# The next image's group norm and convolution in one stage with this image's attention and FFN

### Which function is being tuned?

```python
# layer 0, per image
g = group_norm(x, 32 groups)                       # mean and variance over the whole image
xz = g @ in_proj_w.T; xh, z = split(xz)            # 192 channels each
xc = silu(depthwise_conv3x3(xh) + conv_b)
# four sequences (two diagonal orders, each both ways); delta, B, C from projections
h_t = h_(t-1) * exp(delta_t * A) + (delta_t * u_t) * B_t;  y_t = C_t . h_t    # 4096 steps
y = sum of the four sequences, put back in place
x = x + (layer_norm(y) * silu(z)) @ out_proj_w.T
# layer 1, per image
t = x + attention(layer_norm(x))                   # linear: no softmax, so K'V is a small matrix
t = t + ffn(layer_norm(t))                         # 96 -> 384 -> 96, fp8 operands, fp16 accumulators
```

### Which lines change?

The five stages become three, and the loop's body changes its seams. A first group norm and convolution (image 0) stand ahead of the loop. Then each image runs: scan; combine; and a mixed stage with attention and FFN of image `b` and group norm and convolution of image `f = b + 1`. The last image (`f = None`) has its own copy of the body, in which the mixed stage holds attention and FFN alone.

In the mixed stage TensorE first transposes the next image, then goes through 36 slots; each holds a third of a convolution unit and, from slot 3 on, a piece of attention or of the FFN behind it. ACT and DVE have the two stages' pieces interleaved in a written order, without loops. The image is normalized in four pieces, and the convolution waits piece by piece. The four small products share one bank (3); attention and FFN use banks 3 to 7, the convolution 0 to 2. The next image's load goes chunk by chunk during combine, each part behind its chunk's `d_x1`. `dup_b` lies in `y_d` and `y_hi`, which the scan is done with.

In both layer norms and the group norm the inverse deviation is one power of -0.5 on POOL (128x32, or 96x1) in place of ACT's square root and DVE's reciprocal; DVE scales the variance and adds epsilon ahead of it.

```diff
+            def load_part(b, c):
+
+                sp.dma_start(xtok[:, c * QT:(c + 1) * QT, :], x_dram[bass.ds(b, 1), :, c * QT:(c + 1) * QT, :].rearrange("o p t d -> p (o t) d"))\
+                    .then_inc(x_loaded, 16)
...
-                rendezvous(sp, b, 3)
-                if not last:
-                    load_x(sp, b + 1)
+                if f is not None:
+                    for c in range(NCH):
+                        wait_apart(sp, d_x1, b * NCH + c + 1)
+                        load_part(f, c)
+                rendezvous(sp, b, 2)
...
+            def group_deviation(f):
+
+                pool.wait_ge(gn_v, f * 5 + 5)
+                pool.tensor_tensor(gsm[:, 3:4], gsm[:, 6:7], power[0:D, 0:1], ALU.pow).then_inc(gn_std, 1)
...
+                def scale_rest(ln):
+
                     pool.wait_ge(e_v, b * 8 + ln * 4 + 4)
+                    pool.tensor_tensor(sm[3], sm[1], power[:, :], ALU.pow).then_inc(e_rs, 1)
+                    pool.wait_ge(e_rs, b * 2 + ln + 1)
                     pool.tensor_tensor(xa[:, remaining, 0:D], cen[:, remaining, :], wide(sm[3], remaining), ALU.mult).then_inc(e_xa_rest, 1)
-                rendezvous(pool, b, 4)
+
+                if f is not None:
+                    zero_edges()
+                center_rest(0)
+                if f is not None:
+                    group_deviation(f)
+                scale_rest(0)
+                center_rest(1)
+                scale_rest(1)
+                rendezvous(pool, b, 3)
...
-                act.wait_ge(gn_v, b * 5 + 5)
-                act.activation(gsm[:, 3:4], gsm[:, 2:3], ACT.Sqrt).then_inc(gn_std, 1)
-                act.wait_ge(gn_nb, b + 1)
-                act.activation(xT_img[:, 1:H + 1, 1:W + 1], xT_img[:, 1:H + 1, 1:W + 1], ACT.Identity,
-                               scale=gsm[:, 3:4], bias=gsm[:, 4:5]).then_inc(xt_copied, 1)
...
+            def normalize(f):
+
+                act.wait_ge(gn_nb, f + 1)
+                for q in range(NPIECE):
+                    rows = xT_img[:, 1 + q * (H // NPIECE):1 + (q + 1) * (H // NPIECE), 1:W + 1]
+                    act.activation(rows, rows, ACT.Identity, scale=gsm[:, 3:4], bias=gsm[:, 4:5]).then_inc(xt_copied, 1)
...
-                    act.activation(sm[1], sm[0], ACT.Sqrt, scale=1.0 / D, bias=eps5[:, :]).then_inc(e_sd, 1)
...
+                else:
+                    copy_turned(f)
+                    normalize(f)
+                    squares(0)
+                    silu_lo(f, 0, 0)
+                    save_gram()
+                    save_keyed()
+                    silu_lo(f, 0, 1)
+                    save_folded()
+                    save_turned(0)
+                    silu_hi(f, 0, 0)
+                    save_turned(1)
+                    silu_hi(f, 0, 1)
+                    save_turned(2)
+                    save_turned(3)
+                    silu_lo(f, 1, 0)
+                    squares(1)
+                    silu_lo(f, 1, 1)
+                    quantize(0)
+                    save_up(0, 0)
+                    silu_hi(f, 1, 0)
+                    save_up(0, 1)
+                    silu_hi(f, 1, 1)
+                    save_down(0, 0)
+                    save_down(0, 1)
+                    silu_lo(f, 2, 0)
+                    quantize(1)
+                    save_up(1, 0)
+                    silu_lo(f, 2, 1)
+                    save_up(1, 1)
+                    save_down(1, 0)
+                    save_down(1, 1)
+                    silu_hi(f, 2, 0)
+                    quantize(2)
+                    silu_hi(f, 2, 1)
+                    save_up(2, 0)
+                    save_up(2, 1)
+                    silu_lo(f, 3, 0)
+                    save_down(2, 0)
+                    save_down(2, 1)
+                    quantize(3)
+                    silu_lo(f, 3, 1)
+                    save_up(3, 0)
+                    save_up(3, 1)
+                    save_down(3, 0)
+                    silu_hi(f, 3, 0)
+                    save_down(3, 1)
+                    silu_hi(f, 3, 1)
...
+            def convolve(f, unit, third):
+
+                r2, kind = unit // 3, unit % 3
+                n = f * (NCH // 2) + r2
...
+                if third == 0:
+                    if unit == 0:
+                        pe.wait_ge(edges_done, f * 4 + 4)
+                    pe.wait_ge(xt_copied, f * (NCH + NPIECE) + NCH + min(r2 + 1 + (kind > 0), NPIECE))
+                    pe.wait_ge(conv_silu, n * 12 + (2, 4, 12)[kind])
+                for t in range(3 * third, 3 * third + 3):
+                    if kind < 2:
+                        mm = tap(bank(2 * kind), t, kind, slice(0, P))
+                    else:
                         for par in range(2):
                             mm = tap(bank(1)[par * DHI:(par + 1) * DHI, :], t, par, slice(P, P + DHI))
+                if third == 2:
                     mm.then_inc(conv_done, 1)
-                rendezvous(pe, b, 1)
...
+                if f is not None:
+                    turn_image(f)
+                    group_mean(f)
+                for j in range(UNITS * THIRDS):
+                    if f is not None:
+                        convolve(f, j // THIRDS, j % THIRDS)
+                    if j == 3:
+                        gram()
+                    if j == 4:
+                        keyed()
+                    if j == 5:
+                        key_value()
+                    if j == 6:
+                        folded()
+                        turn_tokens(0)
+                    if j == 7:
+                        mixed()
+                    if 8 <= j < 12:
+                        attend(j - 8)
+                    if 8 <= j < 11:
+                        turn_tokens(j - 7)
+                    if j >= 16 and (j - 16) // 5 < NCH // 2:
+                        c2, stage = (j - 16) // 5, (j - 16) % 5
+                        if stage == 0:
+                            turn_normed(c2)
+                        elif stage < 3:
+                            up(c2, stage - 1)
+                        else:
+                            down(c2, stage - 3)
+                rendezvous(pe, b, 3)
+
+            turn_image(0)
+            group_mean(0)
+            for unit in range(UNITS):
+                for third in range(THIRDS):
+                    convolve(0, unit, third)
+            rendezvous(pe, 0, 0)
...
+                def token_variance(ln):
+
                     dve.wait_ge(e_sqr, b * 4 + ln * 2 + 2)
                     dve.tensor_reduce(sm[0], xa[:, :, 0:D], AX_X, ALU.add).then_inc(e_v, 1)
-                    dve.wait_ge(e_sd, b * 2 + ln + 1)
-                    dve.reciprocal(sm[3], sm[1]).then_inc(e_v, 1)
-                    dve.wait_ge(e_v, v0 + 4)
+                    dve.wait_ge(e_v, b * 8 + ln * 4 + 3)
+                    dve.tensor_scalar(sm[1], sm[0], 1.0 / D, EPS_LN, ALU.mult, ALU.add).then_inc(e_v, 1)
+
+                def scale_most(ln):
+
...
+
+                dve.memset(xa[:, :, D:D + 1], 1.0).then_inc(e_xa, 1)
+                token_mean(0)
+                center_most(0)
+                if f is not None:
+                    group_stats(f)
+                token_variance(0)
+                scale_most(0)
+                if f is None:
...
+                else:
+                    place_lo(f, 0, 0)
+                    mask_heads()
+                    place_lo(f, 0, 1)
+                    save_mixed()
+                    add_attention(0)
+                    place_hi(f, 0, 0)
+                    add_attention(1)
+                    place_hi(f, 0, 1)
+                    add_attention(2)
+                    add_attention(3)
+                    dve.wait_ge(e_x2, b * NCH + NCH)
+                    token_mean(1)
+                    center_most(1)
+                    place_lo(f, 1, 0)
+                    token_variance(1)
+                    scale_most(1)
+                    place_lo(f, 1, 1)
```

More of the change, by code:

```diff
@@ L266, in seq_rows, with small @@
             return ap.rearrange("p (w h) -> p h w", h=H)[:, bass.ds(r0, ROWS), :]
+        NPIECE, UNITS, THIRDS = 4, 3 * (NCH // 2), 3
+        SMALL, G_AT, T1_AT, KV_AT, N1_AT, M_AT = 3, 0, D + 1, 2 * D + 1, 3 * D + 1, 4 * D + 1
+        def small(rows, at, cols):
+            return bank(SMALL)[0:rows, at:at + cols]
         Y_BANK, HI_BANK, LO_BANK = 4, 6, 7
@@ new lines, in silu_hi @@
+            def silu_hi(f, r2, par):
+                n = f * (NCH // 2) + r2
+                act.wait_ge(conv_done, n * 3 + 3)
+                act.wait_ge(u_placed, n * 8 + 2 * (par + 3))
+                half = slice(par * DHI, (par + 1) * DHI)
+                src = bank(1)[half, :].rearrange("p (r w) -> p r w", w=W)
+                for to in (slice(0, DHI), slice(DHI, P)):
+                    for h in range(2):
+                        act.activation(doubled(dup_b[par][1][to, :])[:, :, h * W:(h + 1) * W], src, ACT.Silu, bias=cb[half, 1:2])\
+                            .then_inc(conv_silu, 1)
@@ L815, in _ @@
```

(35 more changed lines are left out.)

452 lines of the change are left out of this document (236 added, 216 removed).

### What did one profiled run look like?

One profiled execution on the slowest core, in us unless ns is written; L12 is line 12 of the kernel. 1 busy time (PEld: TensorE's weight loads), 2 busy tenths in 40 slices (PEclk: granted clock), 3 DMA queues, 4 the chain that ended last, 5 costly groups with the idle time before them and its releaser, 6 DMA issues.

```text
span 12398.7 us, 538287 instructions
## 1 busy us (share of the span) xinstructions
PE 10188.1 (82%) x225056; PEld 5209.8 (42%) x225056; DVE 8920.6 (72%) x8926; ACT 7453.4 (60%) x14181; POOL 8952.0 (72%) x4525
## 2 busy tenths in 40 slices
PE   7888788887888878888788887788878888788887
PEld 3444344443444433444344443344434444334443
DVE  4888558885588855888558885588855888558885
ACT  4666456665566645666456664566645666456664
POOL 4899539885399944998448984499944988449884
PEclk9999889998899978999889998899978999799997
DMA  3555125551255512555124541255513555125451
GB/s 89 133 136 135 50 69 134 135 132 53 69 138 135 139 45 76 134 137 132 46 80 128 136 133 45 75 134 135 137 43 81 134 134 133 40 80 136 134 133 37
DMA packets 1609357, 1304.29 MB, mean 105 GB/s; under 512 B 1272943, under 2 KB 1274512, under 8 KB 1540860
## 3 DMA queue, kind: packets, MB, share of 16 engines
q1 hardware_dynamic: 1606908, 1269.37, 38.3%
HBM read 832.67 MB, written 33.55 MB: 70 GB/s over the span
## 4 chain that ended last, share of the span: by engine, by line
PE 51%; issue 18%; DVE 16%; POOL 6%; ACT 4%; DMA 2%; SPq 2%; DVEq 1%; POOLq 1%; ACTq 0%
PE ps L913 19%; DVE arena L1245 14%; PE ps L952 13%; PE ps L848 6%; PE ps L875 2%; PE ps L886 2%; POOL arena L479 2%; SPq L391 1%; PE ps L944 1%; PE ps L870 1%; PE ps L936 1%; POOL arena L451 1%; ACT arena L663 1%; POOL arena L506 1%; PE ps L1107 1%
## 5 line engine op out<-in xcount | busy, mean ns | idle before, releaser
L1245 DVE TENSOR_TENSOR_SCAN arena<-arena,ps 128x512 f32<-128x512 f32 x6144 | 7308.5, 1253 | 1243.3 <-PE ps L952 955.5
L479 POOL TENSOR_TENSOR arena<-arena 128x1024 f32<-128x1024 f32 x3072 | 7207.4, 2370 | 1029.2 <-ACT arena L645 857.9
L913 PE MATMUL ps<-arena 64*32 64x128 f32 x196608 | 4032.2, 287 | 1325.4 <-DVE arena L1245 842.7
L913 PEld LDWEIGHTS ps<-arena 64*32 64x32 f32 x196608 | 3017.0, 110 | 3439.4 <-issue 3420.5
L663 ACT ACTIVATE arena<-arena,negA 128x512 f32<-128x512 f32 x6144 | 4061.3, 709 | 379.7 <-DVE arena L1245 236.9
L952 PE MATMUL ps<-arena,gather 128*32 128x512 f32 x12288 | 2257.6, 660 | 46.3 <-POOL arena L479 24.3
L451 POOL TENSOR_TENSOR arena<-arena 128x512 f32<-128x512 f32 x512 | 653.2, 1276 | 1030.7 <-ACT arena L598 1030.7
L645 ACT ACTIVATE arena<-arena 128x2 f32<-128x2 f32 x2688 | 533.3, 198 | 1284.2 <-DVE arena L1245 1272.5
L848 PE MATMUL ps<-arena,wconv 96*64 96x512 f32 (+1 forms) x2304 | 779.1, 607 | 47.2 <-POOLq L170 47.2
L952 PEld LDWEIGHTS ps<-arena,gather 128*32 128x32 f32 x12288 | 372.2, 113 | 868.0 <-issue 710.7
L627 ACT ACTIVATE arena<-ps 128x256 f32<-128x256 f32 (+1 forms) x512 | 247.0, 482 | 751.4 <-PE ps L895 750.8
(11 more groups left out here) (172 smaller groups left out, 7573.0 us busy)
## 6 DMA issues: line engine op xcount, KB each, us to landing
arena<-b_runs SPq DMA_DIRECT2D x512, 1024.0 KB, 5.3
arena<-arena SPq DMA_DIRECT2D x6144, 64.0 KB
arena<-c_rows SPq DMA_DIRECT2D x512, 512.0 KB
arena<-in_x SPq DMA_DIRECT2D x128, 192.0 KB, 3.2
out_tokens<-arena SPq DMA_DIRECT2D x64, 192.0 KB, 2.2
c_rows<-arena SPq DMA_DIRECT2D x256, 32.0 KB, 6.9
b_runs<-arena SPq DMA_DIRECT2D x512, 16.0 KB
b_runs<-arena SPq DMA_DIRECT2D x4, 1024.0 KB, 9.1
```

The costliest lines, as they stand in the source:

```text
L479: pool.tensor_tensor(h, h, c_rep[s // NG], ALU.mult).then_inc(weighted, 1)
L913: mm = pe.matmul(to, du_t[ch.par][rows, k, g * CW:(g + 1) * CW], spots[rows, j, :], start=True, stop=True)
L1245: dve.tensor_tensor_scan(h_out[:, a, :][:, flip], decay[s % RDA][:, a, :][:, flip], drive(s % 2)[:, :, a][:, flip], before, ALU.mult, ALU. ...
```

### How fast was the old version?

| | |
|---|---|
| Median of three runs | 12377.69 us (12345.04 to 12405.28) |
| Profiled execution, its own time | 12400.47 us |
| Its span, first to last instruction | 12398.7 us, 538287 instructions |
| TensorE matmul busy | 10188.1 us (82%) |
| TensorE weight load busy | 5209.8 us (42%) |
| DVE busy | 8920.6 us (72%) |
| ACT busy | 7453.4 us (60%) |
| POOL busy | 8952.0 us (72%) |
| Mean granted TensorE clock | 0.902 of full speed |

### What was predicted before the run?

Convolution is bound by TensorE, attention/FFN by a chain of waits. Overlapping saves 41 us in seven images: -287, +12 last image, -2.4 first, so -277 from 12377.7 gives 12101 us; range 11950 to 12240.

### Did it help?

The kernel now needs 2.9% less time.

Four runs of the changed kernel took 12006.64 to 12031.62 us, median 12010.87, beside 12379.39 (12345.04 to 12405.28, four runs) for the kernel before. The ratio is 0.971, 95% interval 0.968 to 0.973: faster by 368 us. 12101 was forecast, with a range down to 11950. The direction, the mechanism and the range held; the gain was a third larger than forecast. The profiled execution took 12007.9 us (before: 12400.5).

A forecast was written before the change was run, and what follows sets the result against it.

The forecast's parts named there:

- the walk: The mixed stage followed along its chain from attention's start: 170 us, 181 with allowances, 187 with the loop's return.
- 1. To the Gram matrix: Mixed stage's start: statistics, normalizing ahead of squares, power 6.5 and scaling end at 36.7 us; TensorE waits 6.
- 2. Attention: Gram matrix to last attention product: 17 us at full clock plus eight convolution thirds, 20.9; ends at 74.7.
- 3. Second layer norm: Chain of 23.4 us including power 6.5; five thirds (13.1 us) cover it, TensorE waits about 10; ends at 98.1.
- 4. FFN: FFN's own 15.4 us plus 19 thirds, 49.6: TensorE is the bound, ends at 163.1.
- The allowances: Added to the mixed stage's 170 us: load 1, low clock after two waits 6, hand-overs among 36 pieces 4; 181.
- The tail: After the last matmul: two SiLU groups 5.11, a small copy 0.5, two placements 1.3; ends at 170.
- the return: The loop's return, now between convolution and scan: 6.0 us, taking the stage from 181 to 187.
- cheap power: Rival: POOL's layer-norm power takes 1.0 us, 102 us less than forecast, about 12000; chance 0.17.
- Queues that bind one another: Rival: in-order queues cost each of 20 FFN slots 1 us, 140 in all, 12240; chance 0.09.
- Low clock over the mix: Rival: TensorE's clock stays low in the mixed stretch; if all thirds run so, 12750; chance 0.06.
- "Nothing": Rival: some wait holds one stage behind the other, only the group norm's head overlaps, about 12370; chance 0.04.

The follow-up runs named there:

- the work in sequence: Changed kernel with attention and FFN first, then the next image's group norm and convolution, on every engine in one barrier-free stage: 12386.87 us, ratio 0.9986.
- the root on ACT: Changed kernel with ACT's square root and DVE's reciprocal back in both layer norms, group norm keeping its power: 11907.86 us, ratio 0.9577.
- whole units: Changed kernel with the convolution in whole units of nine taps at every third slot in place of thirds: 12021.72 us, ratio 0.9757.

### Why was the prediction right, and by how much it was off?

The landmarks of the walk, time 0 being the end of combining (1466.3 in the trace of after):

| Step | forecast | measured |
|---|---|---|
| Gram matrix starts | 36.7, with late load 37.7 | 35.2 |
| last attention product | 74.7 | 75.4 |
| FFN starts | 98.1 | 98.2 |
| last matmul of the mix | 163.1 | 169.1 |
| last placement | 170, with all allowances 181 | 175.6 |
| next scan's first matmul | 187 | 180.7 |
| POOL's power, 128x32 | 6.5 (1.0 to 8.1) | 5.43 |

1. To the Gram matrix: right in its order, 2.5 us too long in its sum. Nearly 0.5 of that is arithmetic: the terms as given add up to 36.2, not 36.7. The power was 1.1 cheaper and the late load of 1 us did not come; normalizing took 4.64 in four pieces against 4.0. The eight statistics on DVE took 0.605 each; the 0.70 of rows 3 is DVE at the pace of ACT's copies, which did not bind here.
2. Attention: 40.2 us against 38.0. The Gram matrix at a clock of 0.76 is 1.7 of the 2.2. Eight thirds between the pieces hide ACT's and DVE's copies, as forecast: the only waits are those listed.
3. Second layer norm: 22.8 us from the last product to the FFN against 23.4, the wait 9.7 against about 10.
4. FFN: 70.9 us from start to last matmul, where 15.4 + 49.6 = 65.0 were forecast. The 5.9 us are the low clock behind the second wait, 6.1 as worked out above. In the third and the seventh stage they were 3.2 us less.
5. The allowances, 10 us on top of the walk. Of the 6 for low clock, 1.7 and 6.1 came in the first stage, and about 6.9 on the average of the seven: the term was there and near in its sum, but not in its parts. Three us for each wait is what neither cost: 1.7 before the Gram matrix, and 6.1 or 2.8 before the FFN after waits of equal length. The 4 for hand-overs failed: from 1578 on TensorE is idle 0.3 us over some forty changes between convolution and other pieces.
6. The tail took 6.5 us against 6.9, the return 5.07 (from 1641.91 to 1646.98) against 6.0. In the seventh stage, which doesn't go back to the loop's start, it was 0.8; the walk had no such case.

Step by step, measured less forecast: -2.5, +2.2, -0.6, +5.9, -10, -0.4, -0.9 make -6.3, which is 187 to 180.7. So part of the agreement is luck: 8.1 us too little and 14.4 too much stand against each other. The seven stages' mean, 179.4, is another 1.3 lower (the one short return gives 0.6 of it, the two short low stretches some 0.8), and that of before was 228.8 and not 228. So 7 x (6.3 + 1.3 + 0.8) = 59 us: 287 became 346. The 51 us of scan and combine, forecast at zero, came on top in the traces.

The last image was forecast at +12 and took +7.1. Its waits for the layer norms are 4.9 us longer each, where 6 were forecast, and the Gram matrix behind the longer wait takes 0.8 more. Of the 3.5 us that came back, 2.2 are TensorE's clock in the attention part, where four groups of 16 products follow one another:

```profile
11929.11 3.57 PE L1263 MATMUL ps<-arena 97*128 97x96 f32 x16 [0.62 <-DVE arena L1538]
...
11939.64 2.00 PE L1263 MATMUL ps<-arena 97*128 97x96 f32 x16
```

The third of the four in the kernel before:

```profile
12333.83 3.70 PE L1107 MATMUL ps<-arena 97*128 97x96 f32 x16
```

The last two of the four took 2.00 us here, while in the kernel before three of them took 3.70. With the work in sequence, and with the root on ACT, all four took 2.00. So an unmixed stage's length depends on when the clock comes back, and by up to 7 us: with the work in sequence the stages range from 223.8 to 231.0. What decides it was not found. It is not the length of the wait: this last image and the one in sequence run the same program and had both waited 24.7 us before the Gram matrix, and two groups were slow in one and none in the other; within the trace in sequence none, two or four groups were slow after waits of 25.3 us.

The rivals: cheap power (12000) is nearer to the median than the forecast, but not for its reason: the power is 5.43 us, not 1.0, and taking it out of the layer norms is worth 14.3 us a stage. Queues that bind one another don't show: no wait of TensorE in the FFN. Low clock over the mix: 0.86 over the stage, 1.00 in 57 us of it. "Nothing" is refuted by the stage in sequence: it gives 227.9, the mix 179.4.

What the prediction did not say is that its own steps 1 and 3 held the change's weak point: the power stood in the walk at 6.5 twice, and with it more low clock. Taking it out makes the changed kernel about 1% faster still (115 us by the stages; the ratios, 0.9577 against 0.9707, are of different comparisons).

### What carries over to other kernels?

Laying a stage bound by TensorE's work beside one bound by a chain of waits took 22% off both stages' time, and it came from the interleaving: the merged seams gave 10.9 us a stage (measured with the two powers in both kernels), and the two powers took 10.0 back. Look first for two complementary stages of different images, then write their order by the walk of the chain. Then read which waits are left and shorten the chain that ends each; an edit that empties a wait twice gains once, and a shorter chain lets the pieces behind it move a slot forward. A wait of TensorE must be priced with the low clock behind it, which here made the 9.7 us wait cost 6.1 us more in most stages and 2.8 in the others. The length of the wait doesn't tell how much, so such a price is a range.

### What did the runs show of the hardware?

- An elementwise power on POOL is dear and nearly all per element. POOL's groups by shape, busy us and mean ns:

```profile
L549 POOL TENSOR_TENSOR arena<-arena,power 128x32 f32<-128x32 f32 x16 | 86.9, 5431 | 123.2 <-DVE arena L1522 123.2
L528 POOL TENSOR_TENSOR arena<-arena,power 128x4 f32<-128x4 f32 x64 | 64.8, 1012 | 414.6 <-DVE arena L1481 414.6
L460 POOL TENSOR_TENSOR gsm<-gsm,power 96x1 f32<-96x1 f32 x8 | 4.4, 553 | 52.6 <-DVE gsm L1386 52.6
```

  (5431 - 1012) / 28 = 158 ns for each element of a partition and 1012 - 4 x 158 = 380 ns fixed; that puts one element at 538, measured 553. A product of 64 more elements costs 114 ns, under 2 ns each.
- The granted clock behind a wait, in the mixed stage. Gram matrix: after 0.8 us idle 1.00 and 5.73 us; after 5.9 us idle 0.76 and 7.40. From the FFN's start on, with TensorE busy all the time, the low level (1.2 GHz) lasts, by kernel and stage: after 9.7 us idle 12.0 to 12.2, 5.6 to 5.7 or 6.1 to 6.4 us; after 7.2 us (whole units) 3.2 to 3.3 or 6.0 to 6.3; after 4.7 us 3.6, 4.3 to 4.6, 6.4 to 6.5 or once 11.5; after 2.2 us 3.5 to 3.8. The Trainium skill, "TensorE: Matmul & The Clock Gate", section "Loop structure matters more than you think", says that matmuls behind long waits run cold. These rows agree. They show besides that equal waits left low stretches of different lengths, and so do the attention groups above.
- Leaving a program loop was cheaper than going back to its start: 0.8 us from the last placement to the next scan's first matmul against 5.0 to 5.1 in the changed kernel, with the same meeting of the engines between. The other kernels with this loop show the same.
- Two ACT table loads of 1.28 us around the root cost TensorE nothing: one lay in ACT's wait for DVE, the other made a SiLU 1.3 us later that nothing of TensorE's was waiting for.
